# Attention pooling with layer norm: tile programs written as loops, penalties and gamma in PSUM, weight vectors loaded as single rows

## The chip, the cores and the metric

One core of a Trainium2 chip runs the kernel. The time is device microseconds (us) of one execution, and a kernel is told by the median over its runs. One further execution was profiled; every row below comes from it. Engines: PE is TensorE (PEld its weight loads), DVE is VectorE, ACT is ScalarE, POOL is GpSimd, SP is SyncE, whose queue issues the loads.

## The reference

```python
scores = jnp.einsum('bld,d->bl', padded_embeddings, w_att) + b_att[0]
mask = jnp.arange(L)[None, :] < lengths[:, None]
scores = jnp.where(mask, scores, -jnp.inf)
attn = jax.nn.softmax(scores, axis=-1)
pooled = jnp.einsum('bld,bl->bd', padded_embeddings, attn)
mu, var = jnp.mean(pooled, -1), jnp.var(pooled, -1)
return (pooled - mu) * rsqrt(var + 1e-5) * ln_gamma + ln_beta
```

The embeddings are 512 x 200 x 128 in fp32 (52.4 MB), the lengths 512 integers; w_att, ln_gamma and ln_beta have 128 elements, b_att one.

## The kernel before, in words

**Tiles.** A tile holds 16 batch entries. Each entry's 200 positions are cut into 8 segments of 25, so that a tile is 128 partitions (16 entries x 8 segments) by 25 rows of 128 elements, 1600 KB. There are 32 tiles, in 4 rounds of 8; 8 buffers (`x_slot`) hold tiles, so tile t can be loaded when tile t - 8 has been summed (L178). The SP queue loads them in order (L180), the first in three pieces and the last in four.

**Scores.** Rows 3 to 11 of a tile are multiplied by w on POOL in two parts, rows 3 to 7 and 8 to 11 (`multiply`, L224), and summed row by row on ACT (`sum_row`, L259). The other 16 rows are multiplied and summed on DVE, one instruction pair a row (`score_rows`, L400); DVE takes w from PSUM (`w_ps`), POOL from SBUF (`w_rep`).

**Softmax.** Two tiles form a pair. Within the even tile t, after five of its rows, DVE walks a chain of five links for the pair (t - 2, t - 1), with a row of t between any two: add the penalty for masked positions (`mask`, L410), maximum within the segment, transpose, maximum over the segments, transpose back (L416 to L433). `mask` needs ACT's and DVE's scores of both tiles. ACT then takes the exponentials of t - 2 and t - 1 (L268) after the first five sums of tile t, and POOL spreads each tile's probabilities into a block form for PE (`spread`, L234): the order on POOL is multiply(t), spread(t - 2), multiply(t + 1), spread(t - 1), and so on.

**Pooling and norm.** PE multiplies the weights by the tile, 25 products a tile (`weighted_sums`, L334), and sums the exponentials (L345). ACT copies each pair's sum out (L273), PE folds it into `raw_ps` (L354), and once a round DVE takes mean and variance (L441 to L449). The end takes standard deviations, reciprocals and the last products, and writes the output (L184, L186).

**Setup.** ACT's queue loads w_att, b_att, ln_gamma and ln_beta, each repeated over 128 partitions by the DMA (L249 to L255); ACT copies w into PSUM (L253). DVE computes positions' penalties for all 32 tiles in one go between its tiles 1 and 2 (`make_penalty`, L379 to L390): a copy from PSUM, a comparison `is_pad` (L383) and `penalty` (L388). All of the program is unrolled: 32 tiles' instructions stand one behind the other on each engine, with waits on constants.

Of the kernel before, what the change touches and what calls it, by code (L numbers as in the profile page):

```python
# [16 lines left out]
def attention_pool_layernorm(nc, x, lengths, w_att, b_att, ln_gamma, ln_beta, out):  # L17
# [18 lines left out]
    POOL_PARTS = (((3, 8), (8, 12)), ((3, 8), (8, 12)))  # L36
    LAST_PARTS = ((3, 8), (8, 12))
# [3 lines left out]
    def loads_of(t):  # L41
        return FIRST_LOADS if t == 0 else LAST_LOADS if t == LAST else LOADS

    def pool_parts(t):
        return LAST_PARTS if t == LAST else POOL_PARTS[t % 2]

    def load_with(t, j):
        return [k for k, (lo, hi) in enumerate(loads_of(t)) if lo <= j < hi][0]

    def dve_rows(t):  # L50
        (lo, _), (_, hi) = pool_parts(t)[0], pool_parts(t)[-1]
        return [j for j in range(ROWS) if not lo <= j < hi]
# [7 lines left out]
    with ExitStack() as ctx:  # L60
# [6 lines left out]
        def sem(name):  # L67
            return ctx.enter_context(nc.semaphore(name))

        xs = [sb(f"x_slot{s}", [P, ROWS, D]) for s in range(SLOTS)]  # L70
        w_rep = sb("w_rep", [P, D])
        gamma_rep = sb("gamma_rep", [P, D])
        beta_rep = sb("beta_rep", [P, D])
        b_rep = sb("b_rep", [P, 1])
# [8 lines left out]
        len_p = sb("len_p", [P, TILES])  # L83
# [3 lines left out]
        dve_prods = sb("dve_prods", [P, 2, ROWS, D])  # L87
# [21 lines left out]
        w_ps = psum("w_ps", [P, 512])  # L109
        len_ps = psum("len_ps", [P, 512])  # L110
        partial_ps = [psum(f"partial_ps{k}", [P, 512]) for k in range(2)]
        raw_ps = psum("raw_ps", [P, 512])
        z_ps = psum("z_ps", [P, 512])

        w_landed = sem("w_landed")
        len_landed = sem("len_landed")
        b_landed = sem("b_landed")
        gamma_landed = sem("gamma_landed")
        beta_landed = sem("beta_landed")
# [6 lines left out]
        w_ps_ready = sem("w_ps_ready")  # L126

        x_landed = [[sem(f"x_landed{s}_{k}") for k in range(max(len(loads_of(t)) for t in range(s, TILES, SLOTS)))]
                    for s in range(SLOTS)]
# [31 lines left out]
        def landed(t, k):  # L161
            return x_landed[t % SLOTS][k]

        def landings(t, k):
            return 16 * sum(k < len(loads_of(u)) for u in range(t % SLOTS, t + 1, SLOTS))

        def chain_of(t):

            return t // 2 if t < LAST - 1 else LAST_PAIR + t - (LAST - 1)
# [3 lines left out]
        @block.sync  # L173
        def _(sp):
            for t in range(TILES):
                s = t % SLOTS
                if t >= SLOTS:
                    sp.wait_ge(tiles_summed, t - SLOTS + 1)  # L178
                for k, (lo, hi) in enumerate(loads_of(t)):
                    sp.dma_start(xs[s][:, lo:hi, :].rearrange("p j d -> p (j d)"),  # L180
                                 x_tiles[t, :, lo * D:hi * D]).then_inc(landed(t, k), 16)

            sp.wait_ge(result_ready, LAST_ROUND)
            sp.dma_start(out_rounds[:, 0:LAST_ROUND, :], result[:, 0:LAST_ROUND, :]).then_inc(out_written, 16)  # L184
            sp.wait_ge(result_ready, ROUNDS)
            sp.dma_start(out_rounds[:, LAST_ROUND, :], result[:, LAST_ROUND, :]).then_inc(out_written, 16)  # L186
            sp.wait_ge(out_written, 2 * 16)

        @block.gpsimd
        def _(pool):  # L190
# [24 lines left out]
            pool.wait_ge(w_landed, 16)  # L215

            def multiply(t):
                if t >= 2:
                    pool.wait_ge(act_scores, t - 1)
                for lo, hi in pool_parts(t):  # L220
                    k = load_with(t, lo)
                    assert k == load_with(t, hi - 1)
                    pool.wait_ge(landed(t, k), landings(t, k))
                    pool.tensor_tensor(pool_prods[:, t % 2, lo - POOL_FIRST:hi - POOL_FIRST, :],  # L224
                                       xs[t % SLOTS][:, lo:hi, :],
                                       w_rep[:, :].unsqueeze(1).to_broadcast([P, hi - lo, D]),
                                       ALU.mult).then_inc(prods_ready, 1)

            def spread(t, lo=0, hi=ROWS):
                b, half = t % BUFS, t % 2  # L230
                pool.wait_ge(probs_ready, t + 1)
                if t >= BUFS:
                    pool.wait_ge(tiles_summed, t - BUFS + 1)
# [6 lines left out]
            for t in range(TILES):  # L240
                multiply(t)
                if t >= 2:
                    spread(t - 2)
            spread(LAST - 1)
            spread(LAST, lo=0, hi=DVE_SPREAD)

        @block.scalar
        def _(act):
            act.dma_start(w_rep[:, :], row_vector(w_att).broadcast_to([P, D])).then_inc(w_landed, 16)  # L249
            act.dma_start(len_i[:, :], len_tiles).then_inc(len_landed, 16)  # L250
            act.dma_start(b_rep[:, :], row_vector(b_att).broadcast_to([P, 1])).then_inc(b_landed, 16)
            act.wait_ge(w_landed, 16)
            act.copy(w_ps[:, 0:D], w_rep[:, :]).then_inc(w_ps_ready, 1)  # L253
            act.dma_start(gamma_rep[:, :], row_vector(ln_gamma).broadcast_to([P, D])).then_inc(gamma_landed, 16)
            act.dma_start(beta_rep[:, :], row_vector(ln_beta).broadcast_to([P, D])).then_inc(beta_landed, 16)  # L255

            def sum_row(t, j):
                prods = pool_prods[:, t % 2, j - POOL_FIRST, :]
                done = act.activation(prods, prods, ACT.Copy, accum_out=scores[:, t % BUFS, j:j + 1])  # L259
                if j == pool_parts(t)[-1][1] - 1:  # L260
                    done.then_inc(act_scores, 1)

            def exponentials(t):
                b, c = t % BUFS, chain_of(t)
                if t >= BUFS:
                    act.wait_ge(z_summed, (t - BUFS) // 2 + 1)
                act.wait_ge(neg_max_ready, c + 1)
                act.activation(probs[:, b, :], masked[:, b, :], ACT.Exp, bias=neg_max[:, t // 2 % 2, t % 2:t % 2 + 1],  # L268
                               accum_out=seg_sum[:, b:b + 1]).then_inc(probs_ready, 1)

            def copy_partial(pair):
                act.wait_ge(tiles_summed, 2 * pair + 2)
                act.copy(partial[:, pair % 2, :], partial_ps[pair % 2][:, 0:D]).then_inc(partial_copied, 1)  # L273

            def square_z(g):
                act.wait_ge(z_summed, GROUPS * (g + 1))
                act.activation(eps_z2[:, g:g + 1], z_ps[:, 0:1], ACT.Square,
                               scale=LN_EPS ** 0.5).then_inc(eps_z2_ready, 1)

            for t in range(TILES):  # L280
                if t >= BUFS:
                    act.wait_ge(masked_ready, chain_of(t - BUFS) + 1)
                for n, (lo, hi) in enumerate(pool_parts(t)):
                    act.wait_ge(prods_ready, 2 * t + n + 1)
                    for j in range(lo, hi):
                        sum_row(t, j)
                    if n == 0 and t == LAST:
                        exponentials(t - 1)
                    elif n == 0 and t >= 2 and t % 2 == 0:
                        exponentials(t - 2)  # L290
                        exponentials(t - 1)
                if t >= 4 and t % 2 == 0:
                    copy_partial((t - 4) // 2)
                if t >= SLOTS and t % SLOTS == 3:
                    square_z(t // SLOTS - 1)
            copy_partial(LAST_PAIR - 1)
            exponentials(LAST)

# [15 lines left out]
            copy_partial(LAST_PAIR)  # L314
# [3 lines left out]
        def _(pe):  # L318
            pe.wait_ge(consts_made, 4)
            pe.wait_ge(len_exp_ready, 1)  # L320
            pe.matmul(len_ps[:, 0:TILES], len_exp[:, :, :].rearrange("t b s -> t (b s)"),  # L321
                      ident[0:TILES, 0:TILES], start=True, stop=True).then_inc(len_p_ready, 1)

            def weighted_sums(t):
                half, b, pair = t % 2, t % BUFS, t // 2
                if half == 0 and pair >= 2:
                    pe.wait_ge(partial_copied, pair - 1)
                pe.wait_ge(weights_ready, t + 1)
                for j in range(ROWS):
                    if t == LAST and j == DVE_SPREAD:  # L330
# [3 lines left out]
                    done = pe.matmul(partial_ps[pair % 2][PB * q:PB * (q + 1), 0:D], weights[:, b, j, :],  # L334
                                     xs[t % SLOTS][:, j, :],
# [3 lines left out]
            def sum_z(pair):  # L339
                q, b = pair % GROUPS, 2 * pair % BUFS  # L340
                rows = slice(PB * q, PB * (q + 1))
                if q == 0 and pair:
                    pe.wait_ge(eps_z2_ready, pair // GROUPS)
                pe.wait_ge(probs_ready, 2 * pair + 2)
# [4 lines left out]
            def fold_groups(pair):  # L349
                q = pair % GROUPS  # L350
                if q == 0 and pair:
                    pe.wait_ge(raw_copied, pair // GROUPS)
                pe.wait_ge(partial_copied, pair + 1)
                pe.matmul(raw_ps[PB * q:PB * (q + 1), 0:D], fold[:, :], partial[:, pair % 2, :],  # L354
                          start=True, stop=True).then_inc(raw_summed, 1)

            for t in range(TILES):
                if t == LAST:
# [184 lines left out]
```

## Time and profile before

| what | value |
|---|---|
| time, median of 3 runs | 152.37 us (151.89 to 153.25) |
| profiled execution | 151.99 us |
| its span, first to last instruction | 150.3 us |
| busy, DVE / POOL / ACT / PE | 133.1 / 118.6 / 104.2 / 69.1 us |
| moved by DMA | 53.24 MB, mean 354 GB/s |
| granted TensorE clock, mean | 0.908 |

The busy times are sums over the whole span and stages with different limits; where the time goes is read from the rows below. The execution's own time is 1.7 us above its span.

### The profile page before, as it was taken

To read this page: it belongs to the slowest core of one execution; us is meant where nothing else is said; L and a number is where in the kernel's file an instruction comes from. 1 tells how busy PE (TensorE), PEld (TensorE's weight loads), DVE (VectorE), ACT (ScalarE), POOL (GpSimd) and SP (SyncE) were. 2 spreads that over 40 slices of the span, in tenths; PEclk is the share of its full clock that TensorE was granted. 3 is DMA by queue.
4 is the path that set the end of the run, shared out by engine and by line. 5 is a ranking of instruction groups with operands and counts; after the bars stand their busy time and mean duration, and the time that the engine had idled before them with its cause. 6 is when DMAs were issued, how large, how long until landed. Compare 5 with 4: busy or idle time off the path is not lost.

```text
span 150.3 us, 5558 instructions
## 1 busy us (share of the span) xinstructions
PE 69.1 (46%) x1698; PEld 60.1 (40%) x1698; DVE 133.1 (89%) x1141; ACT 104.2 (69%) x667; POOL 118.6 (79%) x112
## 2 busy tenths in 40 slices
PE   0001006645376925385844456352529244674580
PEld 0001005544355824264743455442427234663560
DVE  0085999999999999999999999999998998999843
ACT  3060747777879787777777777778787776777870
POOL 7163668979797979797989989797979797897610
PEclk9999999999955799969599977999995999789999
DMA  4899999999999999999999999999999999400002
GB/s 95 271 441 422 424 416 425 426 423 425 433 413 426 421 418 426 420 425 429 419 421 423 419 436 409 435 420 423 412 429 423 426 412 394 182 25 9 2 4 70
DMA packets 6525, 53.24 MB, mean 354 GB/s; under 512 B 864, under 2 KB 1888, under 8 KB 2656
## 3 DMA queue, kind: packets, MB, share of 16 engines
q1 hardware_dynamic: 5872, 52.69, 84.4%
q10 hardware_dynamic: 624, 0.20, 0.7%
q8 instruction: 13, 0.21, 0.6%
q14 instruction: 16, 0.13, 0.2%
HBM read 52.63 MB, written 0.26 MB: 352 GB/s over the span
## 4 chain that ended last, share of the span: by engine, by line
DMA 34%; POOL 32%; issue 12%; DVE 8%; PE 6%; ACT 4%; SPq 2%; POOLq 1%; ACTq 0%; DVEq 0%
DMA x_slot<-r_padded_embeddings_dram 34%; POOL pool_prods L224 25%; POOL weights L234 7%; PE partial_ps L334 5%; DVE dve_prods L400 5%; ACT pool_prods L259 4%; SPq L180 2%; DVE masked L410 1%; POOLq L60 0%; ACT probs L268 0%; DVE stats L441 0%; PE raw_ps L354 0%; DVE scores L400 0%; DVE result L459 0%; DVE scaled L449 0%
## 5 line engine op out<-in xcount | busy, mean ns | idle before, releaser
L400 DVE CUSTOM_DVE_ANT_0 dve_prods<-x_slot,w_ps 128x128 f32<-128x128 f32 x512 | 112.0, 275 | 8.4 <-ACT w_ps L253 4.7
L259 ACT ACTIVATE pool_prods<-pool_prods 128x128 f32<-128x128 f32 x288 | 84.8, 296 | 33.8 <-POOL pool_prods L224 20.3
L224 POOL TENSOR_TENSOR pool_prods<-x_slot,w_rep 128x640 f32<-128x640 f32 x64 | 89.9, 1425 | 9.5 <-DMA x_slot<-r_padded_embeddings_dram 6.0
L334 PE MATMUL partial_ps<-x_slot,weights 128*32 128x128 f32 x1600 | 65.8, 310 | 65.3 <-POOL weights L234 65.3
L334 PEld LDWEIGHTS partial_ps<-x_slot,weights 128*32 128x32 f32 x1600 | 55.5, 124 | 73.6 <-issue 36.9
L259 ACT ACTIVATION_READ_ACCUMULATOR pool_prods<-pool_prods 128x1 f32 x288 | 53.8, 187 | 0.0
L400 DVE DVE_READ_ACCUMULATOR2_ANT scores<- 128x1 f32 x512 | 40.0, 78 | 0.0
L234 POOL TENSOR_TENSOR weights<-probs,sel 128x400 f32<-128x400 f32 (+1 forms) x32 | 27.5, 860 | 15.5 <-ACT probs L268 14.6
L410 DVE TENSOR_TENSOR masked<-scores,penalty 128x50 f32<-128x50 f32 (+1 forms) x17 | 10.5, 615 | 1.8 <-ACT pool_prods L259 1.7
L268 ACT ACTIVATE probs<-masked,neg_max 128x25 f32<-128x25 f32 x32 | 9.6, 302 | 1.7 <-DVE neg_max L433 1.7
L354 PE MATMUL raw_ps<-partial,fold 128*32 128x128 f32 x32 | 7.8, 333 | 0.4 <-ACT partial L273 0.4
L321 PE MATMUL len_ps<-ident,len_exp 32*128 32x32 f32 x2 | 0.6, 392 | 12.0 <-DVE len_exp L376 12.0
L268 ACT ACTIVATION_READ_ACCUMULATOR probs<-masked,neg_max 128x1 f32 x32 | 6.0, 187 | 0.0
L321 PEld LDWEIGHTS len_ps<-ident,len_exp 32*128 32x128 f32 x2 | 0.5, 305 | 12.0 <-issue 12.0
L273 ACT COPY partial<-partial_ps 128x128 f32<-128x128 f32 x16 | 3.9, 245 | 1.2 <-PE partial_ps L334 1.2
L354 PEld LDWEIGHTS raw_ps<-partial,fold 128*32 128x32 f32 x32 | 4.4, 139 | 0.8 <-ACT partial L273 0.6
L345 PEld LDWEIGHTS z_ps<-seg_sum,sel 128*32 128x32 f32 x32 | 3.5, 114 | 0.0
L433 DVE STREAM_TRANSPOSE neg_max<-neg_batch_max 128x32 f32<-128x32 f32 x17 | 3.4, 202 | 0.0
L422 DVE STREAM_TRANSPOSE turned<-seg_max 128x32 f32<-128x32 f32 x17 | 3.4, 202 | 0.0
L416 DVE TENSOR_REDUCE seg_max<-masked 128x2 f32<-128x50 f32 (+1 forms) x17 | 3.3, 192 | 0.0
L346 PE MATMUL z_ps<-seg_sum,sel 128*32 128x1 f32 x32 | 3.3, 171 | 0.0
L345 PE MATMUL z_ps<-seg_sum,sel 128*32 128x1 f32 x32 | 3.3, 171 | 0.0
(37 smaller groups left out, 23.6 us busy)
## 6 DMA issues: line engine op xcount, KB each, us to landing
x_slot<-r_padded_embeddings_dram SPq DMA_DIRECT2D x30, 1600.0 KB, 17.5
x_slot<-r_padded_embeddings_dram SPq DMA_DIRECT2D x3, 512.0 KB, 7.9
x_slot<-r_padded_embeddings_dram SPq DMA_DIRECT2D x2, 576.0 KB, 11.9
x_slot<-r_padded_embeddings_dram SPq DMA_DIRECT2D x1, 320.0 KB, 17.2
x_slot<-r_padded_embeddings_dram SPq DMA_DIRECT2D x1, 192.0 KB, 17.4
out_dram<-result SPq DMA_DIRECT2D x1, 192.0 KB, 2.1
w_rep<-in_L_rec_w_att_dram ACTq DMA_DIRECT2D x1, 64.0 KB, 6.1
gamma_rep<-in_L_rec_ln_gamma_dram ACTq DMA_DIRECT2D x1, 64.0 KB, 8.8
```

The lines of the kernel that those rows point to most:

```text
L224: pool.tensor_tensor(pool_prods[:, t % 2, lo - POOL_FIRST:hi - POOL_FIRST, :], xs[t % SLOTS][:, lo:hi, :], w_rep[:, :].unsqueeze(1).to_bro ...
L234: pool.tensor_tensor(weights[:, b, lo:hi, half * TB:(half + 1) * TB], probs[:, b, lo:hi].unsqueeze(2).to_broadcast([P, hi - lo, TB]), sel[ ...
L259: done = act.activation(prods, prods, ACT.Copy, accum_out=scores[:, t % BUFS, j:j + 1])
L268: act.activation(probs[:, b, :], masked[:, b, :], ACT.Exp, bias=neg_max[:, t // 2 % 2, t % 2:t % 2 + 1], accum_out=seg_sum[:, b:b + 1]).th ...
L273: act.copy(partial[:, pair % 2, :], partial_ps[pair % 2][:, 0:D]).then_inc(partial_copied, 1)
L334: done = pe.matmul(partial_ps[pair % 2][PB * q:PB * (q + 1), 0:D], weights[:, b, j, :], xs[t % SLOTS][:, j, :], start=(m < GROUPS), stop=( ...
L345: pe.matmul(z_ps[rows, 0:1], sel[:, TB:3 * TB], seg_sum[:, b:b + 1], start=True, stop=False)
L354: pe.matmul(raw_ps[PB * q:PB * (q + 1), 0:D], fold[:, :], partial[:, pair % 2, :], start=True, stop=True).then_inc(raw_summed, 1)
L400: done = dve.tensor_tensor_reduce(dve_prods[:, t % 2, i, :], xs[t % SLOTS][:, j, :], w_ps[:, 0:D], 1.0, 0.0, ALU.mult, ALU.add, scores[:, ...
L410: dve.tensor_tensor(masked[:, b:b + n, :], scores[:, b:b + n, :], penalty[:, t:t + n, :], ALU.add).then_inc(masked_ready, 1)
L422: dve.transpose(turned[:, v, :], seg_max[:, v, :]).then_inc(turned_ready, 1)
L433: dve.transpose(neg_max[:, v, :].rearrange("p (b s) -> p b s", s=SEGS), neg_batch_max[:, v, :].unsqueeze(2).to_broadcast([P, QUAD // SEGS, ...
```

## The change

The 32 unrolled tile steps of each compute engine become six unrolled steps, a loop with three iterations of eight steps, and two unrolled steps; SP unrolls its first eight and last eight loads and loops over the two rounds between. In a loop, waits and some addresses depend on a register. `penalty` moves from SBUF to PSUM, and so does a second copy of gamma, for the three rounds inside; `len_p` goes, the comparison reads its PSUM source. The vectors are loaded as single rows and spread over the partitions by PE, a matmul with a row of ones. The operation on var and the centring move from the seventh tile of a round to the sixth.

```diff
+    HEAD = 6
+    def each_tile(eng, step):
+        for t in range(HEAD):
+            step(0, t)
+        with eng.Fori(0, LAST_ROUND) as g:
+            for i in range(HEAD, HEAD + SLOTS):
+                step(g, i)
+        for i in range(HEAD, SLOTS):
+            step(LAST_ROUND, i)
...
-        penalty = sb("penalty", [P, TILES, ROWS])
+        vec_ps = psum("vec_ps", [P, 512])
+        w_ps, gamma_ps = vec_ps[:, 0:D], vec_ps[:, D:2 * D]
+        penalty = psum("penalty", [P, 2 * 512])[:, :].rearrange("p (t j) -> p t j", t=TILES)[:, :, 0:ROWS]
...
+            with sp.Fori(1, LAST_ROUND) as g:
+                for i in range(SLOTS):
+                    sp.wait_ge(tiles_summed, tile(g, i) - SLOTS + 1)
+                    load(g, i)
...
-            act.dma_start(w_rep[:, :], row_vector(w_att).broadcast_to([P, D])).then_inc(w_landed, 16)
+            act.dma_start(rows_in[:, 0:D], row_vector(w_att)).then_inc(w_landed, 16)
             act.dma_start(len_i[:, :], len_tiles).then_inc(len_landed, 16)
-            act.dma_start(b_rep[:, :], row_vector(b_att).broadcast_to([P, 1])).then_inc(b_landed, 16)
-            act.wait_ge(w_landed, 16)
-            act.copy(w_ps[:, 0:D], w_rep[:, :]).then_inc(w_ps_ready, 1)
-            act.dma_start(gamma_rep[:, :], row_vector(ln_gamma).broadcast_to([P, D])).then_inc(gamma_landed, 16)
-            act.dma_start(beta_rep[:, :], row_vector(ln_beta).broadcast_to([P, D])).then_inc(beta_landed, 16)
+            act.dma_start(rows_in[:, D:2 * D], row_vector(ln_gamma)).then_inc(rest_landed, 16)
+            act.dma_start(rows_in[:, 2 * D:3 * D], row_vector(ln_beta)).then_inc(rest_landed, 16)
+            act.dma_start(rows_in[:, 3 * D:3 * D + 1], row_vector(b_att)).then_inc(rest_landed, 16)
+            act.wait_ge(w_ps_ready, 1)
+            act.copy(w_rep[:, :], z_ps[:, 0:D]).then_inc(w_rep_ready, 1)
+            act.wait_ge(rest_ps_ready, 1)
+            act.copy(rest_rep[:, :], z_ps[:, D:3 * D + 1]).then_inc(rest_rep_ready, 1)
...
+            pe.wait_ge(ones_made, 1)
+            pe.wait_ge(w_landed, 16)
+            pe.matmul(z_ps[:, 0:D], ones[:, :], rows_in[:, 0:D], start=True, stop=True)
+            pe.matmul(w_ps, ones[:, :], rows_in[:, 0:D], start=True, stop=True).then_inc(w_ps_ready, 1)
+            pe.wait_ge(rest_landed, 3 * 16)
+            pe.wait_ge(w_rep_ready, 1)
+            pe.matmul(z_ps[:, D:3 * D + 1], ones[:, :], rows_in[:, D:3 * D + 1],
+                      start=True, stop=True).then_inc(rest_ps_ready, 1)
...
-                dve.tensor_copy(len_p[:, :], len_ps[:, 0:TILES]).then_inc(setup_step, 1)
+                dve.tensor_tensor(is_pad[:, :, :], pos[:, :].unsqueeze(1).to_broadcast([P, TILES, ROWS]),
+                                  len_ps.unsqueeze(2).to_broadcast([P, TILES, ROWS]),
+                                  ALU.is_ge).then_inc(setup_step, 1)
...
+                dve.tensor_copy(gamma_ps, gamma_rep).then_inc(setup_step, 1)
+                dve.tensor_scalar(penalty, is_pad[:, :, :], MASKED, b_rep,
                                   ALU.mult, ALU.add).then_inc(setup_step, 1)
...
+            def mask(c, g, i, n):
+                b = i % BUFS
+                dve.wait_ge(dve_scores, tile(g, i) + n)
+                dve.wait_ge(act_scores, tile(g, i) + n)
+                dve.tensor_tensor(masked[:, b:b + n, :], scores[:, b:b + n, :], penalty[:, bass.ds(tile(g, i), n), :],
                                   ALU.add).then_inc(masked_ready, 1)
```

## Rows read from the trace of the kernel before

**Rows 1.** The page, parts 1 and 2: busy us; DMA in 40 slices.

```profile
PE 69.1 (46%) x1698; PEld 60.1 (40%) x1698; DVE 133.1 (89%) x1141; ACT 104.2 (69%) x667; POOL 118.6 (79%) x112
...
DMA  4899999999999999999999999999999999400002
GB/s 95 271 441 422 424 416 425 426 423 425 433 413 426 421 418 426 420 425 429 419 421 423 419 436 409 435 420 423 412 429 423 426 412 394 182 25 9 2 4 70
```

**Rows 2.** The page, DMA queues: packets, MB, share of 16 engines' time.

```profile
q1 hardware_dynamic: 5872, 52.69, 84.4%
q10 hardware_dynamic: 624, 0.20, 0.7%
q8 instruction: 13, 0.21, 0.6%
q14 instruction: 16, 0.13, 0.2%
```

**Rows 3.** The page, chain that ended last, by engine.

```profile
DMA 34%; POOL 32%; issue 12%; DVE 8%; PE 6%; ACT 4%; SPq 2%; POOLq 1%; ACTq 0%; DVEq 0%
```

**Rows 4.** Timeline of POOL, start: start us, us, what [idle before, releaser].

```profile
13.68 2.76 POOL L224 TENSOR_TENSOR pool_prods<-x_slot,w_rep 128x640 f32<-128x640 f32 x2 [3.83 <-DMA x_slot<-r_padded_embeddings_dram]
17.81 3.32 POOL L224 TENSOR_TENSOR pool_prods<-x_slot,w_rep 128x640 f32<-128x640 f32 x2 [1.37 <-DMA x_slot<-r_padded_embeddings_dram]
23.07 0.87 POOL L234 TENSOR_TENSOR weights<-probs,sel 128x400 f32<-128x400 f32 x1 [1.93 <-ACT probs L268]
23.89 2.79 POOL L224 TENSOR_TENSOR pool_prods<-x_slot,w_rep 128x640 f32<-128x640 f32 x2
```

**Rows 5.** Timeline of POOL, tiles 5 to 7, a pattern that repeats.

```profile
31.89 2.79 POOL L224 TENSOR_TENSOR pool_prods<-x_slot,w_rep 128x640 f32<-128x640 f32 x2
...
39.06 0.87 POOL L234 TENSOR_TENSOR weights<-probs,sel 128x400 f32<-128x400 f32 x1 [0.81 <-ACT probs L268]
39.89 2.79 POOL L224 TENSOR_TENSOR pool_prods<-x_slot,w_rep 128x640 f32<-128x640 f32 x2
```

**Rows 6.** Timeline of POOL, products of tiles 28 and 31.

```profile
124.61 2.77 POOL L224 TENSOR_TENSOR pool_prods<-x_slot,w_rep 128x640 f32<-128x640 f32 x2 [0.61 <-DMA x_slot<-r_padded_embeddings_dram]
...
137.01 2.87 POOL L224 TENSOR_TENSOR pool_prods<-x_slot,w_rep 128x640 f32<-128x640 f32 x2
```

**Rows 7.** Timeline of DVE and ACT, penalties and first chain.

```profile
17.19 0.99 DVE L383 TENSOR_TENSOR is_pad<-pos,len_p 128x800 f32<-128x800 f32 x1
...
18.22 1.79 DVE L388 TENSOR_SCALAR penalty<-is_pad,b_rep 128x800 f32<-128x800 f32 x1
...
21.09 0.21 DVE L410 TENSOR_TENSOR masked<-scores,penalty 128x50 f32<-128x50 f32 x1
...
22.58 0.32 ACT L268 ACTIVATE probs<-masked,neg_max 128x25 f32<-128x25 f32 x1 [1.40 <-DVE neg_max L433]
```

**Rows 8.** Line L410: duration ns min/median/max, first and last start.

```profile
L410 DVE TENSOR_TENSOR masked<-scores,penalty x17: 186/693/771, 21.1 to 141.9; 128x50 f32<-128x50 f32 x15, 128x25 f32<-128x25 f32 x2
```

**Rows 9.** Timeline of ACT and DVE around one chain, 133 to 136 us.

```profile
133.22 0.19 ACT L259 ACTIVATION_READ_ACCUMULATOR pool_prods<-pool_prods 128x1 f32 x1
...
133.66 0.55 DVE L410 TENSOR_TENSOR masked<-scores,penalty 128x50 f32<-128x50 f32 x1
...
135.26 0.20 DVE L433 STREAM_TRANSPOSE neg_max<-neg_batch_max 128x32 f32<-128x32 f32 x1
...
135.72 0.30 ACT L268 ACTIVATE probs<-masked,neg_max 128x25 f32<-128x25 f32 x1
```

**Rows 10.** Windows, one of 32 us (eight tiles): busy us and instructions, clock, DMA.

```profile
24.00:56.00 32.00, 19.28 (x422) 16.50 (x422) 31.28 (x279) 24.80 (x165) 28.74 (x25) 0.84 1.01 423
```

**Rows 11.** Chain of waits in time order, between ACT and POOL: start us, us.

```profile
103.18 0.07 issue
```

**Rows 12.** DMA issues: count, KB each, median us to landing.

```profile
out_dram<-result SPq DMA_DIRECT2D x1, 192.0 KB, 2.1
w_rep<-in_L_rec_w_att_dram ACTq DMA_DIRECT2D x1, 64.0 KB, 6.1
```

More of the change, by code:

```diff
@@ L159, in row_vector, with wait_landed, of_round @@
             return v.rearrange("(o d) -> o d", o=1)
[L161 to L169, printed above, removed]
+        def wait_landed(eng, g, i, k):
+            if k == 0:
+                eng.wait_ge(x_landed[i % SLOTS], 16 * (g + i // SLOTS + 1))
+            else:
+                eng.wait_ge((x_first_landed if is_first(g, i) else x_end_landed)[k - 1], 16)
+        def of_round(buf, g):
+            return buf[:, bass.ds(g, 1), :].rearrange("p o d -> p (o d)")
         block = ctx.enter_context(nc.Block())
@@ L238, in spread, with step @@
                     ALU.mult).then_inc(weights_ready, 1)
[L240 to L245, printed above, removed]
+            def step(g, i):
+                multiply(g, i)
+                if since(g, i, 2):
+                    spread(g, i - 2)
+            each_tile(pool, step)
+            spread(LAST_ROUND, SLOTS - 2)
+            spread(LAST_ROUND, SLOTS - 1, lo=0, hi=DVE_SPREAD)
@@ L269, in exponentials, with copy_partial @@
+            def exponentials(g, i, chain):
+                b = i % BUFS
+                if since(g, i, BUFS):
+                    act.wait_ge(z_summed, pair_of(g, i) - 1)
+                act.wait_ge(neg_max_ready, chain + 1)
+                act.activation(probs[:, b, :], masked[:, b, :], ACT.Exp, bias=neg_max[:, i // 2 % 2, i % 2:i % 2 + 1],
                                accum_out=seg_sum[:, b:b + 1]).then_inc(probs_ready, 1)
-            def copy_partial(pair):
-                act.wait_ge(tiles_summed, 2 * pair + 2)
-                act.copy(partial[:, pair % 2, :], partial_ps[pair % 2][:, 0:D]).then_inc(partial_copied, 1)
+            def copy_partial(g, i):
+                half = i // 2 % 2
+                act.wait_ge(tiles_summed, tile(g, i) + 2)
+                act.copy(partial[:, half, :], partial_ps[half][:, 0:D]).then_inc(partial_copied, 1)
@@ L275, in square_z @@
             def square_z(g):
                 act.wait_ge(z_summed, GROUPS * (g + 1))
-                act.activation(eps_z2[:, g:g + 1], z_ps[:, 0:1], ACT.Square,
+                act.activation(eps_z2[:, bass.ds(g, 1)], z_ps[:, 0:1], ACT.Square,
                                scale=LN_EPS ** 0.5).then_inc(eps_z2_ready, 1)
[L280 to L284, printed above, removed]
-                    for j in range(lo, hi):
[L286 to L295, printed above, removed]
@@ L296, in _, with step @@
-            copy_partial(LAST_PAIR - 1)
-            exponentials(LAST)
+            def step(g, i):
+                if since(g, i, BUFS):
+                    act.wait_ge(masked_ready, pair_of(g, i) - 1)
+                for n, (lo, hi) in enumerate(POOL_PARTS):
+                    act.wait_ge(prods_ready, 2 * tile(g, i) + n + 1)
+                    for j in range(lo, hi):
+                        sum_row(g, i, j)
+                    if n == 0 and is_last(g, i):
+                        exponentials(g, i - 1, LAST_PAIR)
+                    elif n == 0 and since(g, i, 2) and i % 2 == 0:
+                        exponentials(g, i - 2, pair_of(g, i) - 1)
+                        exponentials(g, i - 1, pair_of(g, i) - 1)
+                if since(g, i, 4) and i % 2 == 0:
+                    copy_partial(g, i - 4)
+                if since(g, i, SLOTS) and i % SLOTS == 3:
+                    square_z(g + i // SLOTS - 1)
@@ L299, in deviation @@
+            each_tile(act, step)
+            copy_partial(LAST_ROUND, SLOTS - 4)
+            exponentials(LAST_ROUND, SLOTS - 1, LAST_PAIR + 1)
             def deviation(g):
@@ new lines, in step @@
+                if is_last(g, i):
+                    links, c, first, n = CHAIN, LAST_PAIR, i - 1, 1
+                elif i % 2 == 0 and since(g, i, 2):
+                    links, c, first, n = CHAIN, pair_of(g, i) - 1, i - 2, 2
+                score_rows(g, i, 0, CHAIN_AT)
+                for m, link in enumerate(links):
+                    link(c, g, first, n)
+                    score_rows(g, i, CHAIN_AT + m, CHAIN_AT + m + 1)
+                done, s = g + i // SLOTS - 1, i % SLOTS
@@ L497, in _ @@
+                if isinstance(g, int) and tile(g, i) == 0:
+                    expand_lengths()
+                if isinstance(g, int) and tile(g, i) == 1:
+                    make_penalty()
+                    dve.wait_ge(zeros_written, 1)
+            each_tile(dve, step)
             for link in CHAIN:
-                link(chain_of(LAST), LAST, 1)
+                link(LAST_PAIR + 1, LAST_ROUND, SLOTS - 1, 1)
             dve.wait_ge(probs_ready, TILES)
```

282 lines of the change are left out of this document (134 added, 148 removed).

## The prediction

> **What bounds the kernel now.** I read the page's busy times and slices first, then the queues, the chain of waits, and the timelines of POOL, DVE and ACT. The slices show DMA saturated from the third to the thirty-third [rows 1], at about 422 GB/s. A tile of 1600 KB is 1.638 MB, so at that rate it takes 3.88 us. The chain of waits puts a third on DMA, a third on POOL and an eighth on gaps between instructions [rows 3]: no single bound. The compute side has its own pace. POOL's product of tile 5 starts at 31.89 and that of tile 7 at 39.89 [rows 5]: 8.0 us a pair, 3.99 a tile, with one wait of 0.81 a pair for ACT's exponentials. That wait is built in: ACT takes the exponentials behind five sums of rows that POOL itself released, so POOL and ACT set this circle between them. DVE is busy 31.28 of 32 us in the window of eight tiles [rows 10], so it runs at the same pace, and DMA at nearly the same. From tile 3 at 23.89 [rows 4] to tile 31 at 137.01 [rows 6] POOL takes 113.1 us; 28 tiles at 3.99 are 111.7, and the other **1.4 us** are late data, as the wait of 0.61 before tile 28 shows. At that moment the slices have moved 50.7 MB, some 31 tiles, while tile 28 (the 29th) only just landed: the 16 DMA engines are out of step, and the last slices of 25 and 9 GB/s are about one engine's share of 422 [rows 1]. A tile is ready when the last engine is. The instruction fetches of q8 (0.21 MB, with 3396 PE instructions on the page, about 63 bytes each, so these are PE's) take 0.6% of 16 engines, 14.4 us or 1.1 us a packet [rows 1, 2]; on one engine they would explain a laggard. After POOL's last product there are 150.3 - 137.0 = 13.3 us of tail that the change leaves in order.
>
> **Part by part, against the profiled 151.99 us (span 150.3).** That execution is 0.38 us below the median of 152.37, which I add at the end.
>
> *Vectors as rows.* The broadcasts are nearly all of q10, 0.7% of 150.3 us or 1.05 us on each DMA engine [rows 2], and go. The loads behind them come that much earlier: about 0.35 us by tile 1 (w alone is ahead of it), 1.05 from tile 5 on. That w itself comes earlier is worth nothing: tile 1 waits for its data on POOL by 3.83 us [rows 4], which also covers the two matmuls and ACT's copy that now follow the row's landing. How fast a row of 512 bytes lands is bounded by 2.1 us and 6.1 us [rows 12]; even at 6.1 the cover holds. The new wait on ACT for the other rows stands ahead of its sums of tile 0, which the same 3.83 us cover.
>
> *Penalties in PSUM, setup.* `penalty` takes 1.79 us where `is_pad`, with as many elements, takes 0.99 [rows 7]; I take 0.99 after, 0.8 saved (bounds 0 and 0.9). The copy of gamma replaces that of `len_p`. DVE's first chain and so ACT's exponentials, which waited 1.40 us for it [rows 7], come 0.35 + 0.8 = **1.15 us** earlier, and POOL's wait of 1.93 before its first spread [rows 4] shrinks to 0.8, the steady value. So all of it reaches POOL.
>
> *Penalties in PSUM, each chain.* The mask's median is 0.69 us, but 0.21 for the first [rows 7, 8], which started while POOL stood idle. I take 0.21 for all, 0.48 x 15 = 7.2 us less on DVE (bounds 0 and 7.5). On the path it gives **nothing**: the chain's result is ready at 135.46 and ACT uses it at 135.72 [rows 9], because ACT and POOL are not ready sooner. It becomes slack. The Trainium skill ("SBUF — State Buffer", Who interferes with whom) says that a DVE instruction with two SBUF inputs and a GpSimd instruction that reads SBUF exclude each other. By that rule the 0.48 us go, as I assume, and the time on POOL's circle is still 3.99 us a tile.
>
> *Late data.* With rings 1.05 us earlier and POOL 1.15 earlier, the 1.4 us of late data would partly stay. They go only if PE's fetches go too, as they do if a loop's second and third iteration find their instructions on the chip; I take **1.4** (bounds 0.3 and 1.4). Sum of the gains: 2.55 us.
>
> *Loops, registers.* In the loop each wait needs a value from a register. Where a sequencer runs ahead of its engine this is covered. It is not covered behind a real wait, and POOL has one a pair, before the even spread. The nearest row is the gap of 0.07 us between ACT's exponentials and POOL [rows 11]. I take it once more for each of the 12 pairs in the loop: **0.8 us** (bounds 0, and five such steps a pair, 4.2). The moved centring is DVE work inside its slack.
>
> *Loops, back edges.* There are two a compute engine. Rows of this kernel show none. Below, it costs nothing; above, each engine waits for one fetch that competes with the loads. A small transfer lands in 2.1 us [rows 12] and a q14 packet occupies 0.2% x 16 x 150.3 / 16 = 0.3 us [rows 2], so 2.4 us. DVE has slack: the mask could start 0.25 us earlier (ACT's sum ends at 133.41), the result waits 0.26 [rows 9], and the shorter mask gives 0.48: 1.0 in all. I take 0 for the forecast, nearest to the covered fetches of the unrolled program: 29 packets, and no row of steady POOL shows one.
>
> Sum: -2.55 + 0.84 = -1.7, so 150.3 for the profiled execution and **150.7 us** as a median.
>
> **Rivals.** A difference of less than 1% (150.85 to 153.9) can't be told from none here.
>
> *Forecast, 150.7 (0.42).* Its own range is 149.8, with registers free, to 151.6, with twice the register price. Some 0.33 of the 0.42 lies below 150.85.
>
> *The data stay late, 151.8 (0.12).* PE's fetches stay on one DMA engine, or the broadcasts were not what held it: -1.15 - 0.3 + 0.84 = -0.6. For it: only a tile's last engine counts. Against: 1.05 us is a whole engine's saving on all 16.
>
> *DVE misses at the back edge, 153.5 (0.24).* DVE has 279 instructions in eight tiles [rows 10], at 63 bytes 17.6 KB before any register instruction, the longest body but PE's. Each edge costs 2.4 - 1.0 = 1.4 us: -1.7 + 2.8 = +1.1. Against: PE's and DVE's code was fetched unseen so far.
>
> *POOL or ACT stalls at the back edge, 155.5 (0.22), the slower side.* The circle of POOL and ACT has no slack, so 2.4 us twice count in full: -1.7 + 4.8 = +3.1. It decides from 1.6 us an edge on. For it: all loops jump at the same tile, so nothing runs on meanwhile, except DMA, which has over four tiles queued and gives nothing back. Against: POOL has 25 instructions in eight tiles [rows 10], 1.6 KB, likely next to where it jumps from. The Trainium skill ("Runtime: NRT & Kernel Launch", Instruction fetch mechanics) states the rule that speaks against this change: a taken branch whose target is not within the current two pages waits for a fetch of that page. By that rule this rival's or the previous one's time comes out; no row before shows a taken branch in the loop of tiles.
>
> **How the numbers follow.** Faster by over 1%: 0.33 of the forecast and 0.03 of the late-data case, 0.36. Slower by over 1%: 0.22 and 0.05 of the DVE case, 0.27. Within: 0.37. The range is 149.6 to 155.6: below it lie gains beyond the sum, 0.06, above it stalls in which an edge costs more than one fetch, 0.1.
>
> **What would show it.** Right: mask near 0.21 us; POOL's tile 3 near 22.7 and tile 31 near 135.3; no DMA wait on POOL behind tile 3; q10 near nothing; q8 with about half its packets. Wrong: POOL's pair in the loop above 8.1 us (registers); gaps of over 1 us at tiles 14 and 22, where the iterations turn, in the timelines of POOL, ACT or DVE (back edges); tile 3 not earlier (setup); q8 as before and waits for tiles 26 to 28 (late data).

## The result and the profile after

The changed kernel takes **147.92 us** as a median of 4 runs (147.83 to 148.12); the kernel before took 152.13 beside it. The ratio is 0.971 with a 95% interval of 0.966 to 0.976: 2.9% faster, where 150.7 was forecast with a range of 149.6 to 155.6. In e7, e10 and e15 below, one run each was more than 1.5% above the fastest of its kernel and is left out. The profiled execution took 147.84 us, 4.15 less than that of before, with a span of 146.1.

The page after: busy time, GB/s in 40 slices, DMA queues.

```profile
PE 73.2 (50%) x1704; PEld 62.0 (42%) x1704; DVE 126.6 (87%) x1142; ACT 104.5 (72%) x668; POOL 117.8 (81%) x112
...
GB/s 116 432 435 431 419 430 428 422 423 424 435 406 423 417 431 420 424 421 424 421 429 421 428 428 421 435 424 424 431 417 435 424 428 403 267 10 2 0 4 72
...
q1 hardware_dynamic: 5872, 52.69, 86.4%
q8 instruction: 7, 0.11, 0.3%
q14 instruction: 9, 0.07, 0.1%
q10 hardware_dynamic: 56, 0.00, 0.0%
```

DVE has 6.5 us less to do. The second slice is full (432 GB/s, 271 in [rows 1]), the slice at the end in which about one DMA engine's share was moved has shrunk (10, where 25 stood), q8 has 7 packets instead of 13, q14 9 instead of 16, and q10 moves next to nothing [rows 2].

The timeline of POOL after; columns as in [rows 4].

```profile
11.39 2.76 POOL L264 TENSOR_TENSOR pool_prods<-x_slot,w_rep 128x640 f32<-128x640 f32 x2 [3.66 <-DMA x_slot<-r_padded_embeddings_dram]
15.31 2.76 POOL L264 TENSOR_TENSOR pool_prods<-x_slot,w_rep 128x640 f32<-128x640 f32 x2 [1.16 <-DMA x_slot<-r_padded_embeddings_dram]
20.01 0.87 POOL L274 TENSOR_TENSOR weights<-probs,sel 128x400 f32<-128x400 f32 x1 [1.93 <-ACT probs L312]
20.83 2.79 POOL L264 TENSOR_TENSOR pool_prods<-x_slot,w_rep 128x640 f32<-128x640 f32 x2
...
64.52 2.78 POOL L264 TENSOR_TENSOR pool_prods<-x_slot,w_rep 128x640 f32<-128x640 f32 x2 [0.15 <-DMA x_slot<-r_padded_embeddings_dram]
...
132.92 2.78 POOL L264 TENSOR_TENSOR pool_prods<-x_slot,w_rep 128x640 f32<-128x640 f32 x2
```

Against [rows 4, 6]: tile 1 starts 2.29 us earlier (11.39 for 13.68), tile 3 3.06 (20.83 for 23.89), tile 31 4.09 (132.92 for 137.01). From tile 3 to 31 POOL takes 112.09 us where it took 113.12. So the gain of 4.15 us is **2.29 before tile 1, 0.77 between tiles 1 and 3, 1.03 in the long middle** and 0.06 behind.

On DVE, `penalty` in the setup; then the mask after, as [rows 8], and the register instruction ahead of it.

```profile
15.91 1.04 DVE L445 TENSOR_SCALAR penalty<-is_pad,rest_rep 128x800 f32<-128x800 f32 x1
...
L467 DVE TENSOR_TENSOR masked<-scores,penalty x17: 175/207/208, 18.0 to 137.7; 128x50 f32<-128x50 f32 x15, 128x25 f32<-128x25 f32 x2
L467 DVEq FUSED_REGOPS  x12: 57/64/75, 33.3 to 121.4; - x12
```

DVE's waits after: instruction, releaser, us in all, times, longest.

```profile
DVE masked L467 <- ACT pool_prods L303: 5.6, 10, 1.0
...
DVE dve_prods L456 <- issue: 0.5, 2, 0.3
```

`penalty` fell from 1.79 [rows 7] to 1.04 us and the mask from 693 to 207 ns, and DVE now waits 5.6 us for ACT's scores: slack, as forecast. The two waits on "issue" (0.26 and 0.23 us, at 65.1 and 97.1) are the two back edges of the loop, the jumps from its end to its start.

### The profile page after: what moved, and what is told of

The parts are those of the page before. It is cut to its first block, busy times and chain, and to the rows that moved or that the text cites. A ratio compares the mean times of both kernels' runs of the same rounds, so it can differ in the third digit from the quotient of the medians.

```text
span 146.1 us, 5798 instructions
## 1 busy us (share of the span) xinstructions
PE 73.2 (50%) x1704; PEld 62.0 (42%) x1704; DVE 126.6 (87%) x1142; ACT 104.5 (72%) x668; POOL 117.8 (81%) x112
## 4 chain that ended last, share of the span: by engine, by line
POOL 53%; issue 20%; DMA 9%; ACT 7%; PE 5%; POOLq 1%; SPq 1%; DVE 1%; ACTq 0%; DVEq 0%
POOL pool_prods L264 44%; POOL weights L274 9%; DMA x_slot<-r_padded_embeddings_dram 9%; ACT pool_prods L303 6%; PE partial_ps L390 5%; ACT probs L312 1%; SPq L208 1%; PE raw_ps L410 1%; POOLq L82 0%; POOLq L257 0%; POOLq L273 0%; DVE result L515 0%; DVE scaled L505 0%; DVE stats L498 0%; ACT partial L318 0%
## 5 line engine op out<-in xcount | busy, mean ns | idle before, releaser
L456 DVE CUSTOM_DVE_ANT_0 dve_prods<-x_slot,vec_ps 128x128 f32<-128x128 f32 x512 | 112.3, 279 | 6.4 <-DMA x_slot<-r_padded_embeddings_dram 5.7
L390 PE MATMUL partial_ps<-x_slot,weights 128*32 128x128 f32 x1600 | 67.9, 315 | 61.5 <-POOL weights L274 61.5
L390 PEld LDWEIGHTS partial_ps<-x_slot,weights 128*32 128x32 f32 x1600 | 56.2, 126 | 71.1 <-POOL weights L274 67.0
L456 DVE DVE_READ_ACCUMULATOR2_ANT scores<- 128x1 f32 x512 | 42.0, 82 | 0.0
L467 DVE TENSOR_TENSOR masked<-scores,penalty 128x50 f32<-128x50 f32 (+1 forms) x17 | 3.4, 203 | 5.8 <-ACT pool_prods L303 5.6
L410 PE MATMUL raw_ps<-partial,fold 128*32 128x128 f32 x32 | 7.6, 327 | 0.4 <-ACT partial L318 0.4
L410 PEld LDWEIGHTS raw_ps<-partial,fold 128*32 128x32 f32 x32 | 4.2, 135 | 0.8 <-ACT partial L318 0.6
```

What stands on the lines that cost most here:

```text
L390: done = pe.matmul(into[PB * q:PB * (q + 1), 0:D], weights[:, b, j, :], xs[i % SLOTS][:, j, :], start=(m < GROUPS), stop=(m >= 2 * ROWS - ...
L456: done = dve.tensor_tensor_reduce(dve_prods[:, i % 2, n, :], xs[i % SLOTS][:, j, :], w_ps, 1.0, 0.0, ALU.mult, ALU.add, scores[:, i % BUFS ...
```

## The experiments

Times are medians; beside each its ratio to the kernel before in the same rounds. e1 to e6 take the change apart; e7 to e10 and e13 look for the causes of what the forecast missed; e11, e12 and e14 use what was found; e15 repeats the changed kernel.

**e1, the rows alone.** In the kernel before, the four broadcasts become rows spread by matmuls.

```diff
-            act.dma_start(w_rep[:, :], row_vector(w_att).broadcast_to([P, D])).then_inc(w_landed, 16)
+            act.dma_start(rows_in[:, 0:D], row_vector(w_att)).then_inc(w_landed, 16)
...
+            pe.matmul(z_ps[:, 0:D], ones[:, :], rows_in[:, 0:D], start=True, stop=True)
```

> The kernel before with the vectors as single rows alone (unrolled, penalties and gamma in SBUF). Theory (the broadcasts hold up the first loads on the DMA engines or on the queues): POOL's product of tile 1 starts near 11.4 us as after the whole change, instead of 13.7, and tile 3 near 21.6; 149.6 us, 2.5 less than before. Rival (the early start came from the loops' shorter code or from PSUM): tile 1 near 13.3, the 0.35 us that were predicted; 151.5 us.

149.68 us, 0.982 (0.976 to 0.987). POOL, tiles 1 and 3:

```profile
11.34 2.77 POOL L227 TENSOR_TENSOR pool_prods<-x_slot,w_rep 128x640 f32<-128x640 f32 x2 [3.66 <-DMA x_slot<-r_padded_embeddings_dram]
...
21.55 2.79 POOL L227 TENSOR_TENSOR pool_prods<-x_slot,w_rep 128x640 f32<-128x640 f32 x2
```

The whole early start of tile 1 is the vectors' loading, as the theory had it, and so are 2.5 of the 4.2 us.

**e2, penalties and gamma in PSUM alone.**

```diff
-        penalty = sb("penalty", [P, TILES, ROWS])
+        penalty = psum("penalty", [P, 2 * 512])[:, :].rearrange("p (t j) -> p t j", t=TILES)[:, :, 0:ROWS]
```

> The kernel before with penalties and a gamma in PSUM alone (broadcasts kept, unrolled). Theory: tile 1 stays at 13.7 us, the setup gives 0.8 us at tile 3 (23.1 instead of 23.9), and late data take most of that back: 151.6 us. Rival (shorter masks let POOL and ACT run faster): POOL's pair falls below 7.98 us and the time to 150 or less.

152.04 us, 1.000 (0.996 to 1.003), where 151.6 was expected. Tile 3 starts at 23.28, 0.6 us earlier, and tile 31 at 137.11, not earlier: POOL waits for data at five tiles from 14 on, 1.56 us together. In that kernel PSUM bought nothing: what the setup gains is lost again to late data, and POOL's pair did not fall, so the rival fell.

**e3, all loops unrolled.** The changed kernel with `each_tile` and SP's rounds as plain sequences.

```diff
-        with eng.Fori(0, LAST_ROUND) as g:
+        for g in range(LAST_ROUND):
             for i in range(HEAD, HEAD + SLOTS):
```

> The kernel after with every loop unrolled, all else kept. Theory (loops pay by leaving instruction fetches out): q8 back to 13 packets, POOL waits for data at tiles 26 to 28, from tile 3 to 31 about 113.0 us instead of 112.1; 148.8 us. Rival (registers and branches cost as much as the fetches): 147.9. Rival (loops cost net): 147.5.

150.33 us (149.57 to 151.20), 0.987 (0.982 to 0.991), where 148.8 was expected. Two of its DMA queues, as on the page:

```profile
q8 instruction: 13, 0.21, 0.6%
q14 instruction: 16, 0.13, 0.2%
```

And its timeline of POOL at tiles 24, 28 and 31:

```profile
106.08 2.78 POOL L264 TENSOR_TENSOR pool_prods<-x_slot,w_rep 128x640 f32<-128x640 f32 x2 [0.60 <-DMA x_slot<-r_padded_embeddings_dram]
...
122.38 2.78 POOL L264 TENSOR_TENSOR pool_prods<-x_slot,w_rep 128x640 f32<-128x640 f32 x2 [0.29 <-DMA x_slot<-r_padded_embeddings_dram]
...
134.80 2.80 POOL L264 TENSOR_TENSOR pool_prods<-x_slot,w_rep 128x640 f32<-128x640 f32 x2
```

The fetches are back and with them the late data: from tile 3 to 31 POOL takes 113.99 us, 1.9 more than with loops, and 1.38 of it are waits for data (0.15 with loops). The loops do not cost, they pay 1.7 us by each kernel's fastest runs (149.6 to 147.8) and 2.4 by the medians. Against e1 this run shows too that PSUM on top of the rows bought nothing without loops: tile 3 starts 0.74 us earlier than in e1 and tile 31 only 0.13 (134.80 against 134.93), and the fastest runs are 149.57 and 149.53.

**e4, PE alone unrolled,** and **e5, PE alone looped.**

```diff
-            each_tile(pe, step)
+            each_tile(pe, step, unrolled=True)
```

These are the lines of e4. e5 is its reverse: PE keeps its loop, and DVE, ACT, POOL and SP's loads are unrolled.

> The kernel after with PE's program alone unrolled. Theory (PE's fetches, all on one DMA engine, are what made data late): q8 13 packets, the time as with everything unrolled, 148.7 us. Rival (the fetches of all engines matter, or none): 147.9 to 148.1 us.

> The kernel after with PE's program alone in a loop and DVE, ACT, POOL and SP unrolled: the reverse of the last experiment. Theory now (not PE's fetches, of 16 KB, but those of the other engines, of 8 KB, make the data late, as unrolling PE alone brought none back): q8 7 packets, q14 16; waits for data at tiles 24 and 28; 149.4 to 149.7 us. Rival (only both kinds together do it): 148.0 us.

e4 took 148.62 us (147.97 to 149.70), 0.973 (0.966 to 0.980); q8 has 13 packets, q14 9, and POOL waits for data at no tile after tile 2: 112.13 us from tile 3 to 31. e5 took 150.56 us (149.51 to 151.27), 0.989 (0.984 to 0.993); q8 has 7 packets, q14 16, POOL waits for data at tiles 14, 18, 24 and 28, and it takes 114.1 us from tile 3 to 31. **PE's fetches do not make the data late, the other engines' do.** My theory for e4 fell. That for e5 held in its packets and waits; the time was expected at 149.4 to 149.7.

**e6, DVE alone unrolled.**

```diff
-            each_tile(dve, step)
+            each_tile(dve, step, unrolled=True)
```

> The kernel after with DVE's program alone unrolled. Theory: DVE has most of the 8 KB fetches (q14 about 13 packets instead of 9), so most of the late data come back: 149.0 us. Rival (the sum of all counts, with a threshold): 148.0 us.

149.65 us, 0.985 (0.984 to 0.987), where 149.0 was expected; q14 has 13 packets, and POOL takes 113.54 us from tile 3 to 31: 1.45 us more for four packets. Each occupies about 0.3 us by the share in [rows 2], an estimate, so they account for about 1.2 us of it if they all run on the engine that is last anyway. On which engine they run was not read off.

**e7, w alone broadcast,** and **e8, b alone broadcast.** The changed kernel, with one vector repeated over 128 partitions by the DMA again.

```diff
-            act.dma_start(rows_in[:, 0:D], row_vector(w_att)).then_inc(w_landed, 16)
+            act.dma_start(w_rep[:, :], row_vector(w_att).broadcast_to([P, D])).then_inc(w_landed, 16)
```

```diff
+            act.dma_start(b_own[:, :], row_vector(b_att).broadcast_to([P, 1])).then_inc(b_landed, 16)
...
-            act.dma_start(rows_in[:, 3 * D:3 * D + 1], row_vector(b_att)).then_inc(rest_landed, 16)
```

> The kernel after with w alone loaded repeated over 128 partitions again (64 KB, 128 descriptors), and ACT's copy of it into PSUM; the other vectors stay rows. Theory (this transfer holds up the loads beside it): POOL's tile 1 near 13 us instead of 11.4, 149.5 us. Rival (the 128 transfers of four bytes for b do it): tile 1 at 11.5, 148.0 us.

> The kernel after with b alone loaded repeated over 128 partitions (four bytes each, 128 descriptors); the other vectors stay rows. Theory (b's part is small): tile 1 below 12.0 us, 148.2 us. Rival (it is the number of descriptors, not the bytes): as much as w alone, tile 1 near 12.5 us, 149 us.

e7: 149.98 us, 0.990 (0.987 to 0.994); tile 1 at 13.55, 2.16 us late, as its theory had it and more. e8: 149.33 us, 0.983 (0.982 to 0.985); tile 1 at 12.94, 1.55 late, although the transfer carries 512 bytes in all. Its theory (below 12.0) fell, and even its rival (12.5) put b too low. The two do not add up: together they would be 3.71 us, and the four broadcasts of the kernel before cost 2.29.

**e9, the same descriptors, each reading its own address.**

```diff
             act.dma_start(rows_in[:, 0:D], row_vector(w_att)).then_inc(w_landed, 16)
+            act.dma_start(spare[:, :], x[0, 0:P, :]).then_inc(spare_landed, 16)
```

> The kernel after with one transfer more on ACT's queue, issued second, right behind w's row: 128 different rows of 512 bytes of the embeddings into 128 partitions (64 KB, nobody uses it). It has the descriptors of w's broadcast, but each reads an address of its own. Theory (what is slow is many reads of one address): tile 1 below 11.9 us, 148.3 us. Rival (128 small descriptors, or their making, are slow wherever they read): tile 1 near 13.5 us, 149.8 us.

148.53 us (148.14 to 149.49), 0.977 (0.969 to 0.984), tile 1 at 11.77, 0.38 late; in e15, the changed kernel itself, it is 0.24 late (11.63). What all queues moved in the first 8 us, and below it the loads' queue q1 (packets, MB, share of 16 engines), in the order before, after, e7, e8, e9:

```profile
DMA packets 645, 1.60 MB, mean 200 GB/s; under 512 B 165, under 2 KB 293, under 8 KB 642
...
q1 hardware_dynamic: 387, 1.53, 59.8%
```

```profile
DMA packets 542, 2.33 MB, mean 292 GB/s; under 512 B 101, under 2 KB 104, under 8 KB 488
...
q1 hardware_dynamic: 486, 2.33, 77.8%
```

```profile
DMA packets 575, 1.57 MB, mean 196 GB/s; under 512 B 102, under 2 KB 232, under 8 KB 572
...
q1 hardware_dynamic: 377, 1.50, 59.9%
```

```profile
DMA packets 584, 1.68 MB, mean 210 GB/s; under 512 B 199, under 2 KB 200, under 8 KB 580
...
q1 hardware_dynamic: 424, 1.67, 64.5%
```

```profile
DMA packets 675, 2.28 MB, mean 285 GB/s; under 512 B 115, under 2 KB 246, under 8 KB 630
...
q1 hardware_dynamic: 477, 2.21, 74.3%
```

Before, the missing 0.73 MB are 1.7 us at 422 GB/s, most of the 2.29. 64 KB from 128 addresses cost little beyond their own share (e9), 64 KB from one address cost a third of the throughput (e7). So for w the cost hangs on reading one address 128 times; the two runs differ otherwise in that e9's transfer is issued second and w's first, and in how w reaches PSUM. For b, small size and one address were not parted. In all five a packet of the loads takes about 0.2 us (share x 16 engines x 8 us / packets: 0.198 before, 0.205 after, 0.203 in e7). The loads' packets do not get slower, then; there are fewer of them, and the engines stand idle in between. They were not short of work: SP had issued all of tile 0, 1.64 MB, by 2.2 us in each run, and e7 had moved 0.74 MB by 6 us. (Tile 1's load was issued by 3.3 us before and in e7 and by 2.6 in the others, e8 among them.) Why the engines idle stays open.

**e10, penalties in SBUF, looped,** and **e13, the same unrolled.**

```diff
-        penalty = psum("penalty", [P, 2 * 512])[:, :].rearrange("p (t j) -> p t j", t=TILES)[:, :, 0:ROWS]
+        penalty = sb("penalty", [P, TILES, ROWS])
```

> The kernel after with the penalties in SBUF again (gamma stays in PSUM, the comparison reads PSUM). Theory: masks back to 0.69 us, the setup 0.7 us later, and as the loops took the late data away this now reaches the end: 148.7 us. Rival (it is lost in late data as it was in the unrolled kernel): 148.0 us. Rival (the masks take DVE past POOL and ACT): above 149.5.

> The kernel after with the penalties in SBUF, as two runs before, and now with all loops unrolled too. That looped kernel was at 151.8 us and had three waits of 1.9 us on POOL, before tiles 15, 23 and 31, each right behind the round's mean, variance and centring, which the change packed at one place of DVE's program. Theory A (that block alone, 1.1 us of DVE work at one place, makes the long masks late): the three waits stay, 151.5 us. Theory B (it takes the loop's back edge as well, 0.26 us of idle DVE in its trace): at most one such wait is left, and it is 149.8 us as with the vectors as rows alone.

e10: 151.31 us (150.91 to 152.70), 0.996 (0.992 to 1.001), 3.4 us above the change by the medians and 3.1 by the fastest runs, where 148.7 was expected: its rival, masks that take DVE past POOL and ACT (above 149.5), came. e13: 151.88 us (150.66 to 152.26), 0.996 (0.994 to 0.999). The timeline of e10, DVE, ACT and POOL around tile 14:

```profile
64.65 0.18 DVE L501 BATCH_NORM_AGGREGATE mean_var<-stats 128x2 f32<-128x6 f32 x1
...
65.16 0.35 DVE L505 SCALAR_TENSOR_TENSOR scaled<-raw,mean_var,vec_ps 128x128 f32 x1
...
65.77 0.29 DVE L456 CUSTOM_DVE_ANT_0 dve_prods<-x_slot,vec_ps 128x128 f32<-128x128 f32 x1 [0.26 <-issue]
...
66.82 0.67 DVE L467 TENSOR_TENSOR masked<-scores,penalty 128x50 f32<-128x50 f32 x1
...
68.77 0.32 ACT L312 ACTIVATE probs<-masked,neg_max 128x25 f32<-128x25 f32 x1 [0.97 <-DVE neg_max L490]
...
69.34 0.86 POOL L274 TENSOR_TENSOR weights<-probs,sel 128x400 f32<-128x400 f32 x1 [1.92 <-ACT probs L312]
```

Mean, variance and centring stand in one block at the end of tile 13 (64.65 to 65.51), then the back edge (0.26), then the mask, late and long; ACT waits 0.97 us for the chain and POOL 1.92 instead of 0.81. That happens once a round, at 69.34, 102.36 and 135.32: 3 x 1.1 = 3.3 us. The same places in e13, from its timeline of POOL:

```profile
69.37 0.87 POOL L274 TENSOR_TENSOR weights<-probs,sel 128x400 f32<-128x400 f32 x1 [1.89 <-ACT probs L312]
...
101.69 0.87 POOL L274 TENSOR_TENSOR weights<-probs,sel 128x400 f32<-128x400 f32 x1 [0.81 <-ACT probs L312]
...
134.91 0.87 POOL L274 TENSOR_TENSOR weights<-probs,sel 128x400 f32<-128x400 f32 x1 [1.90 <-ACT probs L312]
```

Without back edges two of the three waits stay, 2.2 us over the usual; theory A expected three, theory B at most one. (A wait of 1.10 before tile 21 stands in e1, e3, e5 and e13 alike and is not the block's.) So the block and the long mask suffice for such a wait without an edge, and the time is nearer to A; whether the edge makes the third wait, in the second of the three rounds, isn't shown. e1 is unrolled too and has long masks, but its centring is in the old place, a tile after mean and variance: it has no wait of 1.9 us from tile 3 to 31. Between e1 and e13 gamma and the source of the comparison moved as well.

**e11 and e12, eight rows on POOL in every tile.**

```diff
-    POOL_PARTS = ((3, 8), (8, 12))
-    POOL_FIRST, POOL_ROWS = 3, 9
+    POOL_PARTS = ((3, 7), (7, 11))
+    POOL_FIRST, POOL_ROWS = 3, 8
```

These are the lines of e11; e12 cuts the same eight rows as (3, 8) and (8, 11).

> The kernel after with 8 rows of each tile on POOL and ACT (3 to 6 and 7 to 10) instead of 9, the ninth on DVE. Theory (POOL and ACT set the pace of 3.99 us a tile, DVE has the slack that the short masks gave): POOL's pair falls to 7.7 us, where data set it; tile 31 at 130, 145 us. Rival (DVE becomes the bound): 148 or more.

> The same with the rows on POOL cut as 3 to 7 and 8 to 10, so that ACT's exponentials stand behind five sums and not four. Theory: POOL's pair is 7.68 us by the circle of POOL and ACT, hardly less than data allow, so 145.3 us, at most 0.5 us above the run before. Rival (the circle is tighter than reckoned): 147 us.

147.98 us, 0.971 (0.965 to 0.977), and 147.78 us, 0.973 (0.966 to 0.980): no gain to be told from the noise, and the expected 145 and 145.3 missed. ACT's waits in e11 (us in all, times, longest):

```profile
ACT probs L312 <- DVE neg_max L490: 8.4, 12, 1.9
```

The wait for DVE's chain, 1.4 us in two waits after the change, is 8.4 in twelve: DVE has become the bound, the rival of e11. DVE is busy 31.84 of the 32 us from 104 to 136 in both runs (30.20 after the change): with 34 rows a pair and the round's block it needs what POOL needed. Up to tile 14 the data are the bound: POOL waits 2.98 us for them in e11 and 1.62 in e12. Where neither holds, POOL's pair is 7.5 to 7.8 us, near the 7.7 expected.

**e14, eight rows in odd tiles only,** beside **e15, the changed kernel again.**

```diff
+    EVEN_PARTS = ((3, 8), (8, 12))
+    ODD_PARTS = ((3, 8), (8, 11))
+    def parts_of(i):
+        return ODD_PARTS if i % 2 else EVEN_PARTS
```

> The kernel after with one row of each odd tile moved from POOL and ACT to DVE (8 rows on POOL in odd tiles, 9 in even ones). Theory (with 8 in all tiles DVE became the bound; POOL and ACT at 7.67 us a pair and DVE at 7.7 are then level): POOL's pair 7.7 to 7.8 us where data allow it, 146.8 us. Rival (data that come at 7.7 us a pair and late on one DMA engine leave nothing to win): 147.8 us.

> The kernel after itself, on the same chip and in the same rounds, so that the run before has its neighbour: 147.9 us.

e14: **146.93 us** (146.48 to 148.00), 0.967 (0.963 to 0.971). e15: 147.94 us (147.88 to 149.13), 0.973 (0.970 to 0.977). By the medians e14 is 1.0 us below e15, and by the fastest runs 1.4 (146.48 to 147.88), though the two intervals touch. POOL's tile 31 starts at 131.87, where it starts at 133.13 in e15. Data are not the only bound then; a row moved where DVE has slack shortens the path.

## Why the prediction was right and wrong

The direction and the three places of gain held: before tile 1, in the setup, and in late data. The sum of -1.7 us missed by 2.5. By its own terms:

- **Vectors as rows: the step that failed.** I took 0.35 us at tile 1, by the share of engine time that the broadcasts' packets occupy [rows 2]. It was 2.29 (e1, tile 1 at 11.34). The error was to price a transfer by its own packets and not by what the others lose beside it; [rows 1] held the sign of it, 271 GB/s in the second slice where 422 was usual; the prediction let the saturated stretch begin at the third slice and did not ask why. That alone is 1.9 of the 2.5 us. That w itself landed earlier was worth nothing, as said: tile 1 still waits 3.66 us for data.
- **Penalties, setup: right in size, not in the wait.** 0.8 us was taken, 0.77 measured from tile 1 to tile 3; e1 and e3 at tile 3 (21.55, 20.81) show 0.74. `penalty` went from 1.79 to 1.04 us, not to 0.99. But POOL's wait before its first spread was to shrink from 1.93 to 0.8, and it is still 1.93: the product of tile 2 ahead of it starts 2.50 us earlier with its data and takes 2.76 us instead of 3.32, so that POOL is idle as long as before. The product is long where `penalty` is written to SBUF beside it (3.32, 3.54 in e1, 3.10 in e10) and 2.76 or 2.77 where it goes to PSUM (e2, e3, the change).
- **Penalties, each chain: right in size.** 0.48 us a mask was taken, 0.486 measured, and none of it reached the path in e2. That the change was priced edit by edit hid something: the moved centring was called free inside DVE's slack, and it is free only with the short mask: with the long one (e10) the kernel is 3.1 to 3.4 us slower, of which the setup is 0.3 (tile 3 at 21.15) and the rest the waits behind the block (POOL takes 115.00 us from tile 3 to 31 for 112.09). The two had to be costed together. The looped kernel with long masks and the old place of the centring was not run. The mask takes 693 ns with both inputs in SBUF and 207 with one in PSUM. The Trainium skill ("SBUF — State Buffer", Who interferes with whom) states that two SBUF inputs on DVE contend with a GpSimd instruction that reads SBUF; the trace agrees.
- **Late data: size nearly right, reason wrong.** 1.4 us was taken, 1.03 measured. I blamed PE's fetches of 16 KB; e4 brought six of them back and POOL did not lose by it (112.13 us for 112.09), and e5 and e6 show that the 8 KB fetches of the other engines do it.
- **Registers: too dear.** 0.8 us was taken. From tile 5 to 29 POOL takes 96.1 us, 8.01 a pair against 7.98, so 0.34 in all, with 0.15 of waiting for data in it. The register instruction ahead of a mask takes 64 ns and is covered.
- **Back edges: right.** Nothing on POOL, about 0.25 us each on DVE inside its slack. The rivals of a stall fell. q14 has seven packets fewer than before, and the edges took 0.26 and 0.23 us on DVE, less than the 2.4 that the prediction reckoned for a fetch, so none of that length stood behind one. The Trainium skill ("Runtime: NRT & Kernel Launch", Instruction fetch mechanics) has such a fetch for targets outside the current two pages. The measurement decides for bodies of this size; which part of them the engine still held can't be seen.

Of the rivals' time none came: the data-late case was the nearest in kind, and it too took 0.35 us for the start. Within the forecast's logic, gains of 2.29 + 0.77 + 1.03 us and nothing for registers would have given 147.9 for the profiled execution, which took 147.84, and 148.3 with the 0.38 that the forecast added for the median, which was 147.92.

## What to carry to other kernels

A vector that every partition needs is loaded once and spread on the chip: its cost is what the first loads lose beside it, and the GB/s of the first slices show it. When an edit gives an engine slack and another spends it, take them as one term: look where in its program the engine does its occasional work, and whether the chain that others wait for stands right behind. And before moving work between engines, sum each engine's pair: here DVE had room for one row in two tiles, and two brought nothing more.

## What the runs showed of the hardware

128 reads of one 512-byte address took the DMA engines from 292 to 196 GB/s over the first 8 us (after, e7), 128 reads of different ones only to 285 (e9); 128 transfers of four bytes each, also from one address, took them to 210 (e8). That is more than their bytes explain, and the loads' own packets took 0.2 us each throughout.

`penalty` from SBUF to SBUF on DVE took 1.79 us beside POOL's product, which took 3.32 instead of 2.76; in e10, to SBUF too, 1.35 and 3.10; with its output in PSUM it took 1.04, and the product 2.76.

With loops of eight tiles q14 has 9 packets in place of 16 and q8 7 in place of 13, and a taken back edge shows on DVE as about 0.25 us: the counts fall as if the later turns fetched little or nothing.

Two profiled executions of the changed kernel differ by TensorE's clock at the end. The first rows are from the timelines of PE, the sums of tile 29, the last is a window of four us (busy us of PE, PEld, DVE, ACT and POOL, the clock, DMA). First the change:

```profile
136.58 1.61 PE L390 MATMUL partial_ps<-x_slot,weights 128*32 128x128 f32 x49 [1.85 <-POOL weights L274]
```

And its repetition, e15:

```profile
136.80 2.98 PE L390 MATMUL partial_ps<-x_slot,weights 128*32 128x128 f32 x49 [0.76 <-POOL weights L274]
...
136.00:140.00 4.00, 3.24 (x65) 2.96 (x67) 1.86 (x15) 1.82 (x13) 1.59 (x2) 0.50 0.00 0
```

The granted clock is 1.00 from 130 us to the end in the first, the level of 2.4 GHz. In e15 it is 0.50, the level of 1.2 GHz, from 134 to 140 us. It fell there during the sums of tile 28, which followed a wait of 2.61 us for POOL, and PE had been busy 8.24 of the 16 us up to 136, against 8.54 in the first. The execution with the dip took 149.13 us against 147.84, and 1.1 of the 1.3 us lie behind the start of POOL's last product (14.3 us to the end of the span against 13.2). In the tail ACT's copy waits for these sums, 2.22 us where it waits 0.72 in the first, and its last exponentials stand behind the copy. The profiled executions of e4 and e5 have the dip too, with 14.8 us behind that product. What the clock did in executions without a trace isn't known, so medians of four runs can carry such a step of 1.1 to 1.6 us.
